# Query-weight load behind the first x tile, row sums, centring and score weights one step later, three early tiles

### Which function is being tuned?

```python
def ffn(x, Win, bin_, W1, b1, W2, b2, Wout, bout):      # 1024 -> 64 -> 64x16 -> 64 -> 1024
    s = einsum('btd,dm->btm', x, Win) + bin_
    h = relu(s[..., None] * W1 + b1)
    g = einsum('btmh,mh->btm', h, W2) + b2
    return einsum('btm,md->btd', g, Wout) + bout

def attn(x, Wq, bq, Wqa, bqa, Wk, bk, Wka, bka, Wt, bt):  # 16 heads of 64
    mixed_q, mixed_k = x @ Wq + bq, x @ Wk + bk
    q_w = softmax((mixed_q @ Wqa + bqa) / 8, axis=1)      # over the 4096 rows
    pooled_q = einsum('bsh,bshd->bhd', q_w, heads(mixed_q))
    mixed_qk = mixed_k * pooled_q
    k_w = softmax((mixed_qk @ Wka + bka) / 8, axis=1)
    pooled_k = einsum('bsh,bshd->bhd', k_w, heads(mixed_qk))
    return (pooled_k * mixed_q) @ Wt + bt + mixed_q

x = x + 0.5 * ffn(layernorm(x), ...)
x = x + attn(layernorm(x), ...)
x = x + 0.5 * ffn(layernorm(x), ...)
```

### Which lines change?

The load of `wqf_s` leaves SyncE's first issues and waits for the first x tile. In ScalarE's program the row sums move from its beginning to step 0 of phase A, behind the squares of tile 1. On VectorE `centred` moves from the end of step 0 to the end of step 1. `early` goes from 2 to 3, which moves `score_weights` from step 1 to step 2; within the step it now comes right after the ReLU units, on TensorE and on VectorE.

```diff
@@ -170,7 +170,7 @@
                   "ld_wka", "ld_rows0", "ld_rows1"]
     pool_first = ["ld_xN%d" % t for t in range(NT)] + ["ld_wqa", "ld_own", "ld_woutT", "ld_wout", "ld_row64"]
     others = [n for n in names if n not in sync_first and n not in pool_first]
-    early = 2
+    early = 3
 
     def cgrp(g):
         return (slice(0, 512), slice(512, 1024), slice(1024, ME))[g]
@@ -314,7 +314,6 @@
             e.sem_clear(S[n])
         e.dma_start(out=winf_s, in_=win_l).then_inc(S["ld_win"], 16)
         e.dma_start(out=cols_s[:], in_=cols_l).then_inc(S["ld_cols"], 16)
-        e.dma_start(out=wqf_s, in_=wqT_l).then_inc(S["ld_wqf"], 16)
         e.dma_start(out=eyef_s[:], in_=eye_l).then_inc(S["ld_eye"], 16)
         e.dma_start(out=inner_s[:], in_=inner_l).then_inc(S["ld_inner"], 16)
         for n in others[0::2]:
@@ -327,6 +326,8 @@
         e.dma_start(out=setrow_s[:, 0:D], in_=rows_l[0:1, :]).then_inc(S["ld_rows0"], 16)
         e.dma_start(out=setrow_s[:, D:2 * D], in_=rows_l[1:2, :]).then_inc(S["ld_rows1"], 16)
         e.wait_ge(go, 2)
+        e.wait_ge(S["ld_xN0"], 16)
+        e.dma_start(out=wqf_s, in_=wqT_l).then_inc(S["ld_wqf"], 16)
         e.wait_ge(S["v_wqc"], NCH)
         e.dma_start(out=wqc_d, in_=m_s[:, :, 0:D]).then_inc(S["d_wqc"], 16)
         e.wait_ge(S["d_wqc"], 16)
@@ -521,6 +522,9 @@
                     ffn_in(k - 1)
                 if k + 1 < NT:
                     turn(k + 1)
+                if k == early - 1:
+                    ffn_sum(k - 1, 0, FI)
+                    score_weights()
                 if 0 <= k - 2 < NT:
                     t = k - 2
                     e.wait_ge(S["s_g"], g_no["a", 0, t])
@@ -530,7 +534,7 @@
                         mm = e.matmul(pb[5][:, b * NA:(b + 1) * NA], gte_s[0:65, blk(4 * t + b)],
                                       wx_s[0:65, D:D + NA], start=True, stop=True)
                     mm.then_inc(S["p_wg1"], 1)
-                if 0 <= k - 1 < NT:
+                if 0 <= k - 1 < NT and k != early - 1:
                     ffn_sum(k - 1, 0, FI)
                 if 0 <= k - 2 < NT:
                     t = k - 2
@@ -541,8 +545,6 @@
                         e.matmul(pb[u % 2][:], gte_s[0:65, blk(4 * t + u // 2)],
                                  wx_s[0:65, half(u % 2)], start=True, stop=True).then_inc(
                             S["p_x1"], 1)
-                if k == early - 1:
-                    score_weights()
                 if k == 6:
                     e.wait_ge(S["ld_wtT"], 16)
                     e.wait_ge(S["v_x1"], 8 * (k - 1))
@@ -1026,10 +1030,8 @@
                         updated(0, k - 2, b, pb[0:2])
                 if 0 <= k - 3:
                     rescaled(0, k - 3)
-                if k == 0:
+                if k == 1:
                     centred()
-                if k == early - 1:
-                    score_weights()
                 if k == 6:
                     e.wait_ge(S["p_y0"], 1)
                     for v in range(2):
@@ -1290,16 +1292,19 @@
 
     def scalar_program(e):
         e.wait_ge(go, 2)
-        e.wait_ge(S["ld_wqf"], 16)
-        for c in range(NCH):
-            if c >= 1:
-                e.wait_ge(S["s_wm"], c)
-            e.activation(out=junk_s[:], in_=wqf_s[:, c, :], func=AF.Copy, bias=0.0,
-                         scale=1.0, accum_out=wmean_s[:, 0, c:c + 1]).then_inc(S["s_wm"], 1)
-        e.wait_ge(S["s_wm"], NCH)
         e.wait_ge(S["v_const"], 1)
 
         last_square = []
+
+        def row_sums():
+            e.wait_ge(S["ld_wqf"], 16)
+            e.wait_ge(S[last_square[-1]], last_square.count(last_square[-1]))
+            for c in range(NCH):
+                if c >= 1:
+                    e.wait_ge(S["s_wm"], c)
+                e.activation(out=junk_s[:], in_=wqf_s[:, c, :], func=AF.Copy, bias=0.0,
+                             scale=1.0, accum_out=wmean_s[:, 0, c:c + 1]).then_inc(S["s_wm"], 1)
+            e.wait_ge(S["s_wm"], NCH)
 
         def square(name, nb, key):
             if last_square:
@@ -1378,6 +1383,8 @@
                     e.wait_ge(S["ld_xN%d" % (k + 1)], 16)
                     for b in range(4):
                         square("s_sqa", 4 * (k + 1) + b, "ss0")
+                if k == 0:
+                    row_sums()
                 if 0 <= k - 1 < NT:
                     t = k - 1
                     ffn_out(("a", 0, t), gte_s[0:64, t * TT:(t + 1) * TT], kap_s)
```

### What does the profiler show before the change?

How to read it: one execution, slowest core, us unless ns; L and a number is a source line. 1 busy time by engine, 2 the same in 40 slices (tenths; PEclk the granted TensorE clock), 3 DMA queues, 4 the chain that set the end, 5 groups by cost and what they waited for, 6 DMA issues and landing times.

```text
span 947.6 us, 16007 instructions; the slowest of 8 cores (944.6 to 947.6 us)
## 1 busy us (share of the span) xinstructions
PE 710.8 (75%) x5006; PEld 337.9 (36%) x5006; DVE 528.3 (56%) x1364; ACT 395.6 (42%) x774; POOL 32.4 (3%) x50
## 2 busy tenths in 40 slices
PE   1367777745679998898889666536679989888884
PEld 1344435212234444444334223113234444444431
DVE  3465786753432356667766766553342455666665
ACT  0755886350202143455665566741111243333331
POOL 1100000000000000000000001000000000000000
PEclk9976887556579999999898765555579999999995
DMA  8999700833500635886646557804400002222224
GB/s 220 136 192 169 118 1 1 137 42 80 99 1 1 89 65 140 153 171 144 128 115 134 135 133 140 150 1 95 84 0 1 1 1 90 89 90 90 90 90 178
DMA packets 30551, 89.91 MB, mean 95 GB/s; under 512 B 3778, under 2 KB 4034, under 8 KB 28804
## 3 DMA queue, kind: packets, MB, share of 16 engines
q0 software_dynamic: 18736, 44.37, 31.5%
q1 hardware_dynamic: 11732, 44.50, 12.7%
HBM read 97.58 MB, written 35.65 MB: 141 GB/s over the span
## 4 chain that ended last, share of the span: by engine, by line
PE 64%; DVE 18%; issue 10%; ACT 5%; DMA 3%; DVEq 1%; ACTq 0%; POOL 0%; POOLq 0%
PE pb L711 25%; PE pb L475 8%; PE pb L681 5%; DVE xN_s L991 5%; PE pb L729 3%; PE pb L720 3%; DVE hbuf_s L919 3%; DMA wxt_s<-woutT_l 3%; PE pb L573 2%; DVE r_s L1248 2%; PE pb L714 2%; PE pb L665 2%; ACT junk_s L1308 2%; PE pb L602 1%; PE pb L760 1%
## 5 line engine op out<-in xcount | busy, mean ns | idle before, releaser
L1308 ACT ACTIVATE junk_s<-xN_s 128x1024 bf16<-128x1024 bf16 x192 | 202.5, 1054 | 189.2 <-DVE xN_s L1183 164.9
L711 PE MATMUL pb<-m_s,xT_s 128*128 128x512 bf16 x1024 | 265.0, 388 | 0.6 <-DVE r_s L1248 0.6
L1183 DVE SCALAR_TENSOR_TENSOR xN_s<-pb,stat_r,xN_s 128x512 bf16<-128x512 f32 x128 | 96.1, 751 | 123.7 <-PE pb L720 123.5
L475 PE MATMUL pb<-hbuf_s,w2d_s 128*128 128x256 bf16 (+1 forms) x432 | 103.1, 327 | 62.4 <-DVE hbuf_s L919 60.9
L711 PEld LDWEIGHTS pb<-m_s,xT_s 128*128 128x128 bf16 x1024 | 98.3, 99 | 124.2 <-issue 20.2
L919 DVE TENSOR_SCALAR hbuf_s<-sT_s,inner_s,nb_s 128x256 bf16<-128x256 bf16 (+1 forms) x356 | 102.9, 356 | 10.2 <-ACT sT_s L1326 9.9
L714 PE MATMUL pb<-m_s,xT_s 128*128 128x66 bf16 x512 | 99.0, 193 | 0.0
L1248 DVE TENSOR_TENSOR r_s<-pb,xN_s 128x512 f32<-128x512 f32 x128 | 82.1, 685 | 20.3 <-PE pb L729 20.1
L991 DVE TENSOR_TENSOR xN_s<-pb,xN_s 128x512 bf16<-128x512 f32 x128 | 82.4, 685 | 13.2 <-PE pb L737 8.9
L475 PEld LDWEIGHTS pb<-hbuf_s,w2d_s 128*128 128x128 bf16 x432 | 42.7, 99 | 121.4 <-issue 110.1
L1333 ACT ACTIVATE hbuf_s<-sT_s,inner_s 128x256 bf16<-128x256 bf16 (+1 forms) x76 | 49.3, 649 | 36.3 <-PE pb L475 33.3
(11 more groups left out here) (207 smaller groups left out, 706.2 us busy)
## 6 DMA issues: line engine op xcount, KB each, us to landing
out<-r_s SPq DMA_DIRECT2D x64, 512.0 KB, 2.7
xN_s<-xN POOLq DMA_DIRECT2D x8, 1024.0 KB, 22.9
xT_s<-xT POOLq DMA_DIRECT2D x8, 1024.0 KB, 14.0
xN_s<-xN POOLq DMA_DIRECT2D x16, 512.0 KB, 7.4
r_s<-wqT_l SPq DMA_DIRECT2D x1, 4096.0 KB, 19.8
r_s<-wkT_l POOLq DMA_DIRECT2D x2, 2048.0 KB, 31.4
r_s<-wq_l POOLq DMA_DIRECT2D x2, 2048.0 KB, 16.8
m_s<-wk_l POOLq DMA_DIRECT2D x2, 2048.0 KB, 19.1
```

The lines of the kernel that those rows point to most:

```text
L475: e.matmul(pb[7][:, ffn_cols(f)], w2d_s[:, unit_par(f, u), :], h_slot(f, u), start=(u == 0), stop=(u == FI - 1)).then_inc(S["p_dg"], 1)
L711: e.matmul(out[:], xT_s[:, k, c, blk(b)], m_s[:, c, half(v)], start=(c == 0), stop=False)
L1183: e.scalar_tensor_tensor(out=xN_s[:, nb, half(v)], in0=banks[v][:], scalar=stats["r1"][:, nb:nb + 1], in1=xN_s[:, nb, half(v)], op0=ALU.mu ...
L1308: e.activation(out=junk_s[:], in_=xN_s[:, nb, :], func=AF.Square, bias=0.0, scale=1.0, accum_out=stats[key][:, nb:nb + 1]).then_inc(S[name ...
```

### How long did it take before?

| | us |
|---|---|
| median of 3 runs | 949.36 (948.98 to 950.5) |
| profiled execution, its own time | 949.12 |
| its span, slowest core | 947.6 |
| spans of the 8 cores | 944.6 to 947.6 |
| busy: TensorE / VectorE / ScalarE / GpSimd | 710.8 / 528.3 / 395.6 / 32.4 |
| software DMA queue (GpSimd's), 44.37 MB | 31.5% of 16 engines' span |
| hardware DMA queue (SyncE's), 44.50 MB | 12.7% of 16 engines' span |
| granted TensorE clock, mean of each core | 0.81 to 0.819 of full speed |

### What was expected?

In start-up and the first three steps no engine is full; the chain between VectorE, ScalarE and TensorE bounds. +1.0 to the ReLU units and +1.6 after gave 949.4 + 2.6 = 952.0 us, range 947.5 to 955.5.

### Did it help?

The kernel now needs 1.4% more time.

The kernel with the change takes 962.96 us (median of 4 runs, 959.86 to 963.77), the kernel before 949.42 us beside it: 1.0135 times as long, interval 1.0110 to 1.0159. It is 13.5 us slower.

The account below looks back on a forecast made before the run.

Parts of the forecast that it names:

- The start moves by 8.6 us: Start-up: with the weight held back, VectorE's 8.6 us wait for the small Wout^T load goes; its memsets then bound the start.
- The table load comes in front of the first transposed copy: ScalarE, start: the 1.28 us table load comes later, before the first transposed copy; about 0.7 us of it shows, an estimate.
- The FFN copy comes at 55.0 us: ScalarE, step 1: 53.0 - 8.6 + 0.7 + 9.85 = 55.0, so ReLU units start about 1 us later than before.
- only as a risk, without a term: Step 0: a second tile landing late beside the weight would delay it; the range leaned to slower for this, no size.
- The centring and the score weights add 1.6 us: Step 1 onward: centring 5.4 on VectorE plus 0.9 late columns, minus 4.2 hidden and 0.5 overlapping turns, is +1.6 us.
- The term of 4.2 us that was to hide: Behind the centring hide tile 2's projection, 2.3 us, and the 1.9 us gap before it, formerly serial after the score weights.
- The 0.9 us for a third tile's late score columns: Late score columns for a third early tile add half of 1.87 us, 0.9.
- The delay is carried whole to the end: Later steps keep their order and the chain does not let go of a delay, so all +2.6 us reach the end.
- The counter-case: Row sums hide, some 8 us of the start stay, less 1.6, about 943 us; chance of faster 0.2.

### Why the prediction had the direction right and the size wrong

The forecast was +2.6 us (952.0, range 947.5 to 955.5). Measured were +13.5 (949.4 to 963.0). The main cause of the loss is ScalarE's eight row sums, 9.85 us of work that ran in idle time at the start and now stands in ScalarE's order ahead of two things that the chain waits for: the FFN copy, its copy of the projected tile 0 for the ReLU units, and its copies of the transposed tile 2. With the row sums left out (means set to zero, everything else as changed) the kernel takes 949.7 us, as long as before. With the same sums moved a few instructions on, behind those copies, it takes 956.7. The forecast had the row sums in its sum at full length; what it lacked is elsewhere. Of the 10.9 us between forecast and result, 4.9 arose ahead of the first ReLU units, where the second tile was late, and 3.5 in the steps of the centring and the score weights, both on the median core; most of the rest is the slowest core, as the points below say.

Point by point:

- The start moves by 8.6 us, bounded by VectorE's memsets. Right: the first transpose moved from 30.9 to 21.9 us (medians of the cores), and VectorE has no wait between its memsets and its copies any more.
- The table load comes in front of the first transposed copy, and 0.7 us of it shows. It stands there, at 27.01, 1.28 us long. What it costs could not be seen by itself, since the wait for the second tile followed and would cover it. The Trainium skill, "ScalarE: Activation LUTs", What ACT_TABLE_LOAD costs, gives about 1283 ns for the load and about 1380 ns more for a drain at every switch to a different set. The trace agrees on the load; behind it the first copy started at 28.30, so no drain stood behind this load, which had no activation before it.
- The FFN copy comes at 55.0 us, and the ReLU units 1 us later than before. Here the prediction failed. The ReLU units came 5.9 us later (57.9 to 63.8, medians of the cores). That the row sums are exposed was right; the step that failed was the silent one before it, that the second x tile is there when TensorE wants it at 35 us. The prediction named this only as a risk, without a term. The weight's load, 4 MB, was issued at 15.9 us, at the same moment as the second tile's, and TensorE turned that tile at 37.5 to 41.1, about 5 us late. With the weight held back until the second tile had landed, that tile took under 12 us instead of about 25, and the kernel 959.0 us. Even then the third tile was late in its place.
- The centring and the score weights add 1.6 us between the ReLU units and the correction. Here it failed too. That stretch grew from 27.3 to 32.4 us, by 5.1. The term of 4.2 us that was to hide (the projection of tile 2, and a 1.9 us gap in front of it) was sized too high. The projection did hide behind the centring. The gap of 1.9 us was that of the slowest core; the other seven had 0 to 0.8 us, and the median of the eight was 0.3. And it did not go away but came back right behind the score weights, 0.7 to 3.4 us long, 2.6 on the median core. The 0.9 us for a third tile's late score columns was right (2.73 us in place of 1.87). With only the score weights moved and the third early tile, the kernel took 951.8 us, 2 us more than before, and the stretch grew by 1.2 us. For the centring alone no run was made; it has at most the other 3.9 us of the 5.1, and that is an estimate by subtraction.
- The delay is carried whole to the end. Right: 11.0 us at the correction, 11.1 at phase B, about 10.6 in the span of the median core. The last 3 us come from the slowest core, which the sum did not have; why it fell further behind the others is open.
- The counter-case, that the row sums hide and the start stays, for 943 us. It did not come: TensorE waited 12.29 us for ScalarE's copy of tile 2. Only with the row sums gone, and the second tile on time, does the kernel get under its old time, by 0.1% (947.4 us beside 948.6).

As for the start: with the weight's load back in its old place and all the rest changed, the first transpose came 8.7 us later and the kernel took 965.8 us. So the earlier start was worth 2.8 us in the time. On the median core it was still worth 4.1 us at the ReLU units and 4.5 at the end; the other 4.6 were lost to the late second tile before the ReLU units, and the last 2 on the slowest core. The traffic did not shrink: the DMA engines were busy almost without a break in both kernels until about 110 us, and holding one load back only chooses which reader waits: the small constants before, the second tile with the change, the third tile with the weight one place further back.

This agrees with the Trainium skill, "DMA: Bandwidth & Descriptors", Issuing engines are not separate DMA queues: transfers issued by different engines run on the same 16 DMA engines and interleave. In this case's numbers, a 1 MB tile landed in 24.7 us beside the 4 MB weight and in 11.6 without it.

### What carries over to other kernels?

Before a piece of preparation is moved out of an idle start, look in the engine's order at what stands directly behind its new place, and price it at full length if the chain reads any of that; on the engine that also does the chain's copies, one position further on was worth 5 to 6 us here. An earlier start is only worth what the next loads allow, so give each tile of the first steps a landing time of its own in the sum, beside the large transfer that was moved next to it. A gap that no wait explains should not be booked as saved when the order changes, and not from one core: here it was 1.9 us on the core that was read, 0.3 on the median core, and it came back at another place.

### What did the runs show of the hardware that was not expected?

The share of the 16 DMA engines was not even. The weight, 4 MB on the hardware queue, landed in 19.1 us, while the 1 MB tile on the software queue, issued 0.24 us after it, took 24.7. Moved back in time by 12 us, the weight took 21.1 us, and the third tile, issued at 18.49, took 29.1 and was late in turn.

TensorE had a gap of 0.7 to 3.4 us that no wait explains, in front of the same matmul, the fourth of four of the first correction, on all eight cores with the change and in all six other kernels that have the score weights in step 2 (0.4 to 3.4 us there). In the kernel before it stood behind the first of the 32 matmuls of a projection, on the four cores that show it, 0.6 to 1.9 us. It keeps its place in the instruction stream, and the trace points to the fetching of TensorE's instructions. The profile has a DMA queue of its own for instructions, and on it stands, just ahead of the gap's end, one packet of 16 KB. The kernel after, slowest core: the queue in the whole kernel, and in the half microsecond from 95.0:

```profile
q8 instruction: 44, 0.72, 0.3%
...
q8 instruction: 1, 0.02, 13.3%
```

This packet started at 95.42, and the fourth matmul at 97.92. On the eight cores the matmul came at times from 91.69 to 97.92, but always 2.2 to 2.7 us behind the start of that packet; in the six other kernels it was 2.2 to 3.0 us on all 48 cores. In the kernel before, the four cores with a gap have the packet at 71.75 to 72.31, and go on 2.3 to 3.2 us later. The four cores without a gap have it at 66.50 to 68.63, 6 us and more before the projection begins. So the gap goes with a late instruction packet on every core, and it is there only where the packet is late. What makes it late was not tested; that the heavy DMA traffic does is a guess, since packets of the same queue passed through that traffic in time too. The Trainium skill, "Runtime: NRT & Kernel Launch", Instruction fetch mechanics, has each engine's instructions come by DMA in blocks of 16 KiB, 256 instructions, with the cost mostly hidden. The trace agrees on the size of the packets; hidden it was not here, with up to 3.4 us.

A row's granted clock and the time of its matmuls did not always agree. The windows of the kernel after, slowest core (stretch, its length, busy time and count of each engine, granted clock, DMA share, GB/s), and three rows of the timeline:

```profile
40.00:50.00 10.00, 6.99 (x82) 6.49 (x82) 2.38 (x6) 6.16 (x11) 1.49 (x2) 1.00 1.06 167
50.00:61.00 11.00, 0.12 (x3) 0.00 (x0) 0.80 (x2) 10.12 (x19) 1.23 (x2) 0.63 1.07 162
61.00:70.00 9.00, 6.32 (x38) 3.56 (x39) 5.51 (x20) 7.38 (x14) 0.25 (x1) 0.50 1.08 167
...
43.39 1.87 PE L488 MATMUL pb<-eyeb_s,xN_s 128*128 128x128 bf16 x16 [0.41 <-ACT xT_s L1354]
...
62.41 1.86 PE L488 MATMUL pb<-eyeb_s,xN_s 128*128 128x128 bf16 x16 [12.29 <-ACT xT_s L1354]
...
70.91 1.06 PE L488 MATMUL pb<-eyeb_s,xN_s 128*128 128x128 bf16 x16
```

TensorE was busy for 0.12 us between 50 and 61, and from 61 to 70 its granted clock was 0.50, the 1.2 GHz level. It would be easy to say that the stall slowed it. But sixteen transposes took 1.87 us before the stall, where the row shows 1.00, and 1.86 behind it; the fast ones, 1.06 us, come at 70.91. So these rows do not show that the stall cost more than its length.
